# Opening transfers joined: xT with two heads' weights, both rotary tables, constants with vectors

## What was changed

`a_w1` is placed behind `a_w0` in the packed array, so that `xT` and both heads' weights are 3 KB side by side in each row: one transfer of 384 KB into a tile `first` takes the place of three. The two rotary tables come in one transfer of 256 KB, now second on SyncE's queue, and signal one semaphore; `const` and `vec` come in one of 205 KB, now second on ScalarE's queue. `aw_part(1)` is the third issue of SyncE, where it was the sixth.

```diff
@@ -59,7 +59,7 @@
 N_EXP = 2 * FF + FT
 
 PACKED = (
-    ("xT", S), ("a_w0", S), ("ctx_tok", CT * D), ("a_rope", 2 * S), ("a_w1", S), ("const", N_CONST), ("vec", N_VEC),
+    ("xT", S), ("a_w0", S), ("a_w1", S), ("a_rope", 2 * S), ("ctx_tok", CT * D), ("const", N_CONST), ("vec", N_VEC),
     ("a_w2", 512), ("a_w3", 512), ("a_w4", 512), ("a_wvo0", 1024), ("a_wvo1", 1024),
     ("x_w", 3072), ("x_cos", SC), ("x_sin", SC), ("x_tok", S), ("rows", 3 * D), ("x_wo", 1024), ("f_wqk", 1024),
     ("f_wv", D), ("f_wo", D), ("gate_w", E),
@@ -116,11 +116,11 @@
 
 
     idle = sb("idle", [P, 512], BF16)
-    const = sb("const", [P, N_CONST])
+    consts = sb("consts", [P, N_CONST + N_VEC])
+    const, vec = consts[:, 0:N_CONST], consts[:, N_CONST:N_CONST + N_VEC]
     ident = const[:, C_ID:C_ID + P]
     ident16 = sb("ident16", [P, P], BF16)
     mask16 = sb("mask16", [P, 4, P], BF16)
-    vec = sb("vec", [P, N_VEC])
     qk_bias = sb("qk_bias", [P, 2, FG])
     low_bias = sb("low_bias", [P, 2, FG])
     euler = sb("euler", [P, 1])
@@ -136,7 +136,8 @@
     norm = sb("norm", [P, NT, D])
     ctx_tok = sb("ctx_tok", [P, CT, D])
 
-    xT = sb("xT", [P, S])
+    first = sb("first", [P, 3 * S])
+    xT = first[:, 0:S]
     cT = sb("cT", [P, SC])
     cT_hi, cT_lo = sb("cT_hi", [P, SC], F32R), sb("cT_lo", [P, SC], F32R)
     lT = sb("lT", [P, S])
@@ -202,9 +203,8 @@
     y_out = sb("y_out", [P, 1, D])
 
 
-    in_const, in_xT, in_cos, in_sin, in_ctx, in_vec, in_xtok, in_cs = sems(
-        "in_const in_xT in_cos in_sin in_ctx in_vec in_xtok in_cs")
-    in_aw = [sem(f"in_aw{c}") for c in range(5)]
+    in_const, in_xT, in_rope, in_ctx, in_xtok, in_cs = sems("in_const in_xT in_rope in_ctx in_xtok in_cs")
+    in_aw = [sem(f"in_aw{c}") for c in range(3)]
     in_xw = [sem(f"in_xw{c}") for c in range(4)]
     in_wvo = [sem(f"in_wvo{g}") for g in range(2)]
     in_late, in_ex, out_done = sems("in_late in_ex out_done")
@@ -359,14 +359,11 @@
 
         @block.sync
         def _(sp):
-            sp.dma_start(xT[:], packed(a, "xT")).then_inc(in_xT, 16)
-
-            def aw_head(u):
-                cs = slice(u * 256, u * 256 + 256)
-                sp.dma_start(aw[:, cs], packed(a, f"a_w{u}")).then_inc(in_aw[u], 16)
+            sp.dma_start(first[:], packed(a, "xT", 0, 3 * S)).then_inc(in_xT, 16)
+            sp.dma_start(a_rope.rearrange("p j n -> p (j n)"), packed(a, "a_rope")).then_inc(in_rope, 16)
 
             def aw_part(c):
-                sp.dma_start(aw[:, c * 512:(c + 1) * 512], packed(a, f"a_w{c + 1}")).then_inc(in_aw[c + 1], 16)
+                sp.dma_start(aw[:, c * 512:(c + 1) * 512], packed(a, f"a_w{c + 1}")).then_inc(in_aw[c - 1], 16)
 
             def xw_part(c):
                 cs = slice(c * 512, c * 512 + 512)
@@ -375,10 +372,6 @@
             def wvo_part(g):
                 sp.dma_start(arena_a[:, 2048 + 1024 * g:3072 + 1024 * g], packed(a, f"a_wvo{g}")).then_inc(in_wvo[g], 16)
 
-            aw_head(0)
-            aw_head(1)
-            sp.dma_start(const[:], packed(a, "const")).then_inc(in_const, 16)
-            sp.dma_start(vec[:], packed(a, "vec")).then_inc(in_vec, 16)
             aw_part(1)
             wvo_part(0)
             xw_part(0)
@@ -472,13 +465,15 @@
             def head_rows(u):
 
                 pe.wait_ge(in_xT, 16)
-                pe.wait_ge(in_aw[u if u < 2 else u // 2 + 1], 16)
+                if u >= 2:
+                    pe.wait_ge(in_aw[u // 2 - 1], 16)
                 earlier = [v for v in range(u) if ROWS_BANK[v] == ROWS_BANK[u]]
                 if earlier:
                     pe.wait_ge(a_rot, earlier[-1] + 1)
                 for j in range(2):
                     ws = slice(u * 256 + j * P, u * 256 + j * P + P)
-                    last = pe.matmul(PS[:, ROWS_BANK[u], j * S:(j + 1) * S], aw[:, ws], xT[:], start=True, stop=True)
+                    w = aw[:, ws] if u >= 2 else first[:, S + ws.start:S + ws.stop]
+                    last = pe.matmul(PS[:, ROWS_BANK[u], j * S:(j + 1) * S], w, xT, start=True, stop=True)
                 last.then_inc(a_qk, 1)
 
             head_rows(0)
@@ -779,8 +774,7 @@
 
 
             act.dma_start(ctx_tok[:].rearrange("p t d -> p (t d)"), packed(a, "ctx_tok")).then_inc(in_ctx, 16)
-            act.dma_start(a_rope[:, 0, :], packed(a, "a_rope", 0, S)).then_inc(in_cos, 16)
-            act.dma_start(a_rope[:, 1, :], packed(a, "a_rope", S, 2 * S)).then_inc(in_sin, 16)
+            act.dma_start(consts[:], packed(a, "const", 0, N_CONST + N_VEC)).then_inc(in_const, 16)
             act.wait_ge(p_half, 1)
             act.activation(warm[:], half[:], ACT.Exp).then_inc(p_warm, 1)
 
@@ -822,7 +816,7 @@
                 act.activation(ctx_tok[:, t, :], ctx_tok[:, t, :], ACT.Identity, bias=c_shift[:, t:t + 1],
                                scale=ln_c.r[:, t:t + 1]).then_inc(ln_c.out, 1)
             act.wait_ge(c_T, 1)
-            act.wait_ge(in_vec, 16)
+            act.wait_ge(in_const, 16)
             act.activation(cT[:], bank(CB), ACT.Identity, bias=vec[:, V_CTX + 1:V_CTX + 2],
                            scale=vec[:, V_CTX:V_CTX + 1]).then_inc(c_act, 1)
             act.wait_ge(c_act, 1)
@@ -987,13 +981,12 @@
                 u = k
                 if u < AH:
                     dve.wait_ge(a_qk, u + 1)
-                    dve.wait_ge(in_cos, 16)
+                    dve.wait_ge(in_rope, 16)
                     wait(dve, a_S, u - 1)
                     raw = bank(ROWS_BANK[u])
                     both = "p (w n) -> p w n"
                     dve.tensor_tensor(rot[:, u % 2, 0, :].rearrange(both, w=2), raw.rearrange(both, w=2),
                                       a_rope[:, 0, :].unsqueeze(1).to_broadcast([P, 2, S]), ALU.mult)
-                    dve.wait_ge(in_sin, 16)
                     for r in range(2):
                         to, fr = slice(64 * r, 64 * r + 64), slice(64 - 64 * r, 128 - 64 * r)
                         last = dve.tensor_tensor(rot[to, u % 2, 1, :].rearrange(both, w=2),
@@ -1253,7 +1246,7 @@
                         pool.wait_ge(x_s2, 2 * s + m + 1)
                         pool.tensor_tensor(xs[:, n % 2, hs, :], xs[:, n % 2, hs, :], xs_b[:, hs, :], ALU.add)\
                             .then_inc(x_s1, 1)
-            pool.wait_ge(in_vec, 16)
+            pool.wait_ge(in_const, 16)
             pool.wait_ge(in_late, LATE)
 
             pool.tensor_scalar(f_wqk[:, 0:FG * P], f_wqk[:, 0:FG * P], FD ** -0.5, None, ALU.mult).then_inc(f_wq, 1)
```

## What the kernel has to compute

```python
def attn(x, wq, wk, wv, wo):                 # 8 heads of 128, causal, rotary
    q = rope(einsum('bim,mhd->bhid', x, wq))
    k = rope(einsum('bim,mhd->bhid', x, wk))
    v = einsum('bim,mhd->bhid', x, wv)
    p = softmax(einsum('bhid,bhjd->bhij', q, k) / 128 - 1e30 * mask)
    return einsum('bhid,hdm->bim', einsum('bhij,bhjd->bhid', p, v), wo)

def xattn(lat, ctx, cos, sin, ..., Wq, Wkv, Wo, bo):   # 16 heads of 64
    lat, ctx = layer_norm(lat), layer_norm(ctx)        # with gain and shift
    q, (k, v) = lat @ Wq, split(ctx @ Wkv)
    p = softmax(clip(q @ apply_rope(k, cos, sin).T / 8, -11, 11))
    return (p @ v) @ Wo + bo

def ffn(x, ...):      # causal attention of 16 heads of 8, then top-2 of 8 experts of 512
    x = x + attention(layer_norm(x))
    return x + moe(layer_norm(x))

x = layernorm(x + attn(x, ...))
x = layernorm(x + xattn(x, ctx_1024, ...))
x = layernorm(x + ffn(x, ...))
```

## Baseline

| | us |
|---|---|
| median of 3 runs | 140.25 |
| lowest, highest | 139.91, 140.31 |
| the profiled execution | 140.24 |
| its span on the slowest core (core 3) | 138.5 |
| spans of the 8 cores | 137.4 to 138.5 |
| granted TensorE clock of the cores | 0.992 to 1.000 |

### Profiler output for the unedited kernel

The page is one execution under the profiler, slowest core; times in us unless marked ns, Lnnn a source line. Parts: engine busy times, 40 slices in busy tenths (PEclk is TensorE's granted clock), DMA queues, the critical chain, the costliest instruction groups (busy, mean ns, idle before and its releaser), DMA issues.

```text
span 138.5 us, 3059 instructions; the slowest of 8 cores (137.4 to 138.5 us)
## 1 busy us (share of the span) xinstructions
PE 126.6 (91%) x1172; PEld 91.1 (66%) x1172; DVE 85.6 (62%) x188; ACT 70.9 (51%) x177; POOL 75.5 (55%) x73
## 2 busy tenths in 40 slices
PE   6967989999999989999999999978989999999980
PEld 2436768997788766567657756644745565799970
DVE  0475898978867765428868867575299763343232
ACT  3042967564874448543552450400598875465640
POOL 2316564999999698899699599934100001110001
PEclk9999999999999999999999999999999999999998
DMA  4999999400000589960000000000000000000000
GB/s 115 171 268 268 311 310 304 156 5 2 0 0 5 121 259 316 290 233 2 5 2 5 0 5 0 0 5 0 0 0 0 5 5 0 5 0 0 0 0 19
DMA packets 5214, 11.04 MB, mean 80 GB/s; under 512 B 840, under 2 KB 2256, under 8 KB 5200
## 3 DMA queue, kind: packets, MB, share of 16 engines
q1 hardware_dynamic: 4768, 10.33, 25.2%
q10 hardware_dynamic: 432, 0.52, 1.6%
HBM read 10.79 MB, written 0.07 MB: 78 GB/s over the span
## 4 chain that ended last, share of the span: by engine, by line
PE 52%; issue 13%; DVE 12%; POOL 8%; ACT 6%; DMA 6%; SPq 2%; POOLq 0%; DVEq 0%; ACTq 0%
PE PS L573 7%; PE PS L616 7%; DMA arena_a<-in_pack 6%; PE PS L513 4%; DVE xrd L1040 4%; PE PS L629 3%; POOL kT L1199 3%; POOL kT L1197 3%; PE PS L481 3%; PE PS L470 2%; PE PS L461 2%; PE PS L503 2%; ACT f_hi L907 2%; DVE arena_x L1036 2%; ACT arena_x L916 2%
## 5 line engine op out<-in xcount | busy, mean ns | idle before, releaser
L886 ACT ACTIVATE arena_x<-PS 128x1024 f32<-128x1024 f32 x16 | 15.5, 1024 | 16.7 <-PE PS L573 16.7
L1036 DVE TENSOR_SCALAR arena_x<-arena_x 128x1024 f32<-128x1024 f32 x16 | 15.3, 979 | 10.6 <-ACT arena_x L886 10.6
L573 PE MATMUL PS<-qS,kT 32*128 32x256 f32 x256 | 16.1, 387 | 0.7 <-POOL kT L1199 0.3
L616 PE MATMUL PS<-arena_x,xv 128*32 128x256 f32 x256 | 15.4, 381 | 0.4 <-DVE arena_x L1036 0.4
L573 PEld LDWEIGHTS PS<-qS,kT 32*128 32x128 f32 x256 | 12.6, 184 | 4.2 <-issue 3.1
L115 PE MATMUL PS<-idle 128*128 128x512 bf16 x44 | 12.0, 415 | 1.3 <-POOL idle L1202 1.3
L1216 POOL TENSOR_TENSOR arena_a<-arena_a 128x512 f32<-128x512 f32 x8 | 10.2, 1277 | 5.2 <-DVE arena_a L999 5.2
L616 PEld LDWEIGHTS PS<-arena_x,xv 128*32 128x32 f32 x256 | 8.0, 110 | 6.6 <-DVE arena_x L1036 1.2
L1249 POOL TENSOR_TENSOR xs<-arena_x 128x512 f32<-128x512 f32 x8 | 11.3, 1432 | 0.6 <-DVE arena_x L1036 0.6
L954 ACT ACTIVATE k_t<-PS,arena_a 128x128 f32<-128x128 f32 x32 | 9.1, 365 | 5.0 <-PE PS L755 5.0
L1249 POOL TENSOR_TENSOR xs_b<-arena_x 128x512 f32<-128x512 f32 x6 | 9.7, 1631 | 3.5 <-DVE arena_x L1036 3.5
(11 more groups left out here) (177 smaller groups left out, 289.8 us busy)
## 6 DMA issues: line engine op xcount, KB each, us to landing
arena_a<-in_experts SPq DMA_DIRECT2D x8, 514.0 KB, 9.8
arena_a<-in_pack SPq DMA_DIRECT2D x2, 512.0 KB, 9.5
arena_x<-in_pack SPq DMA_DIRECT2D x4, 256.0 KB, 10.7
arena_a<-in_pack SPq DMA_DIRECT2D x3, 256.0 KB, 9.1
xwq<-in_pack SPq DMA_DIRECT2D x1, 512.0 KB
x_wo<-in_pack SPq DMA_DIRECT2D x1, 512.0 KB
f_wqk<-in_pack SPq DMA_DIRECT2D x1, 512.0 KB
ctx_tok<-in_pack ACTq DMA_DIRECT2D x1, 256.0 KB, 3.3
```

The costliest lines, as they stand in the source:

```text
L573: last = pe.matmul(PS[:, SB + i, c * S:(c + 1) * S], kT[r, n, part, ks], qS[r, n % 2, part * S:(part + 1) * S], start=(part == 0), stop=(p ...
L616: last = pe.matmul(PS[32 * i:32 * i + 32, out_bank(n), part * S:(part + 1) * S], xv[:, 2 * j + c, 4 * n + i, part, :], xp[:, s % 2, i, c, ...
L886: act.activation(xp[:, s % 2, 2 * m:2 * m + 2, :, :].rearrange("p i c n -> p (i c n)"), PS[:, SB + 2 * m:SB + 2 * m + 2, :].rearrange("p a ...
L1036: dve.tensor_scalar(p, p, CLIP_LO, CLIP_HI, ALU.max, ALU.min).then_inc(x_clip, 1)
```

## Forecast, written ahead of the run

Arriving data was taken to bound the kernel until about 18 us, with the rotation as second limit. First scores moving from 12.46 to about 11.7 us gave 140.25 - 0.75 = 139.5 us, range 138.8 to 140.4.

## Measured

The kernel needs nearly the same time, 0.43% more.

| | before | after |
|---|---|---|
| median, us | 140.18 | 140.60 |
| ratio (95% interval) | | 1.0043 (1.0022 to 1.0064) |
| the profiled execution, us | 140.24 | 140.5 |
| spans of its 8 cores, us | 137.4 to 138.5 | 137.3 to 138.7 |
| slowest core of that execution | core 3 | cores 0 and 2 |

The kernel became slower by 0.43% (0.22 to 0.64%, that is 0.3 to 0.9 us). The ratio is no quotient of the two medians, which lie 0.42 us apart. One of the ten executions of the changed kernel, of 158.21 us, had four cores at granted clocks of 0.81 to 0.83 and stays out of the ratio.

A forecast was written before the change was run, and what follows sets the result against it.

The forecast's parts named there:

- Data bounds the opening, and the opening decides: Arriving data bounds the kernel until about 18 us; then TensorE, almost without a gap, carries the scores' 0.75 us along.
- The weights of heads 2 and 3 come 1 us earlier: Transfer issued after two others, not five, with larger rows: weights land at about 10.0 us, 1 us earlier.
- Some 230 GB/s early, where 185: DMA engines at 3 to 6 us: larger rows raise the rate from 185 GB/s to some 230 GB/s.
- What the weights are worth: Earlier weights make TensorE ready for the first scores at about 11.5 us; the scores move from 12.46 to about 11.7.
- the rotation behind: Second limit before the first scores: VectorE's 0.69 + 1.39 us for head 0, then GpSimd's 1.27 us.
- The table whole at 8.2 us: Joined rotary table, needed whole before the first product, expected at 8.2 us, where the sine half ended a wait at 8.50.
- The sum behind the term: From the table to the first scores: 8.2 + 2.1 + 1.3 gives 11.6 to 11.7 us.
- Head 0's rows don't gain, and the 384 KB are there: TensorE comes to head 0's rows from its warm-up at 6.40 us, and the joined 384 KB should be there.
- What was only hinted at: Within the way to a slower kernel: the 384 KB share the engines with `ctx_tok` and land at 7.5 us.
- The strongest way to the other side: 384 KB land at 7.5, table at 9.5, rotation ends at 12.9, scores slip half a microsecond: 140.8 us; chance of slower 0.12.

## Review

### Why the prediction was wrong

The forecast was 139.5 us, faster by 0.5%, in a range of 138.8 to 140.4; the kernel takes 140.60 us, slower by 0.43% (interval 0.22 to 0.64%).

**The main cause.** Both rotary tables now come as one transfer of 256 KB behind one of 384 KB, and VectorE's first product of head 0 needs all of it. Before, that product needed only the cosine half, which landed at 6.8 us (mean of 8 cores); the whole table lands at 8.3 us in the mean, and at 9.1 on the slowest core. Before, the product began 0.03 us after head 0's rows were there; in the changed kernel it begins 0.46 us after them, and on the slowest core at 9.18 us where 8.61 was the latest. VectorE (2.1 us), GpSimd (1.3 us) and the first scores follow with 0.2 us of hand-offs, and the end of each core is those scores' start plus 126 us. With the table alone put back into two transfers in the same place the kernel took 140.33 us, a ratio of 1.0014 (0.9999 to 1.0029) against the 1.0043 of the change, with a mean delay of 0.20 us. The difference of the two ratios is 0.29%, estimated from their intervals 0.03 to 0.55%, so most of the loss goes with the joined table, within a wide interval. In the kernel before, the wait for the whole table alone, with all transfers as they were, made the mean core 0.26 us longer over all timed executions (give or take 0.08).

**Data bounds the opening, and the opening decides.** The forecast said that TensorE carries any gain or loss of the first scores to the end. This held: in the profiled executions of the two kernels and of six variants of them, a core's span less the start of its first scores was 125.9 to 126.2 us on 63 of 64 cores.

**The weights of heads 2 and 3 come 1 us earlier.** They were expected at about 10.0 us where 10.96, and for the slowest core this was right: they land at 9.9 us at the latest. In the mean of the cores they gain less, 10.1 to 9.4 us.

**Some 230 GB/s early, where 185.** This was right in the mean and wrong for the cores that decide. From 3 to 6 us the eight cores moved 192 GB/s in the mean before and 231 after; but cores 0, 2, 5 and 7 moved 185 to 219 and the other four 250 to 274. The slowest core is one of the first four.

**What the weights are worth.** Here the forecast failed first: it booked 1 us for them, cut to 0.75 by the rotation behind. It read one core, the slowest, where they came 1.07 us after all else was ready. On five of the other seven cores of that same execution they cost nothing, and GpSimd's sum released the scores; the mean over the cores was 0.23 us, and that much was gained. But the slowest core counts: had the weights cost nothing anywhere, the core whose warm-up ended last would have been the slowest, with its first scores at 12.19 us in place of 12.46. So at most 0.27 us could be had from them.

**The table whole at 8.2 us.** This is the term that turned the sign. It was right in the mean (8.3 us) and 0.9 us off on the slowest core, where the table landed at 9.08 us. The queues did move more (1,611 KB by 9 us on that core; 1,521 KB on the slowest core before), but the 384 KB were the first of them and the table came behind. The sum behind the term was short too: from the table's 8.2 us to the scores' 11.6 to 11.7 it counted the engines' work alone, 3.4 us, where the traces have 3.7 us from the landing to the first scores (9.08 to 12.76), hand-offs included. And a table at 8.2 us on every core would not have brought the gain either: on one core the statistics on `ctx_tok` kept VectorE until 8.84 us, and its first scores started at 12.42, against 12.46 for the latest before.

**Head 0's rows don't gain, and the 384 KB are there.** The rows start at 6.88 us on average, 6.89 before. The 384 KB were not there on two cores: TensorE's first weight load waited for them for 0.40 and 0.28 us, till 7.19 and 7.33 us. The table and `ctx_tok` came later still there, so this cost nothing more.

**What was only hinted at.** `ctx_tok` shares the DMA engines with the 384 KB. It came at 4.08 to 5.49 us before and at 5.05 to 7.50 in the changed kernel, and VectorE's statistics on it (1.4 us in all) stand ahead of the rotation in its program. With the 384 KB again in three transfers it was back at 4.03 to 5.29 us, but the kernel took 140.67 us, since the table was late all the same (8.7 us in the mean). With only the 384 KB joined and all else as before, the kernel took 140.53 us, a ratio of 1.0019 (1.0001 to 1.0037). There four cores were late, and on three of them VectorE went from the statistics straight into the product; on the fourth, the slowest, the cosine half landed 0.1 us after their end. The cost there was that of `ctx_tok`, hardly of the table. In the changed kernel the statistics end at 8.76 us on the slowest core, 0.4 us before the product starts; they are the limit right behind the table. By the Trainium skill, page "DMA: Bandwidth & Descriptors", section "Queues, rings and completion order", each DMA engine takes turns between the queues that have work, a whole packet at a time. The trace agrees as far as it can: the 384 KB and the 256 KB of `ctx_tok`, 128 rows each, land within 0.2 us of each other on every core, and against rows of 3 KB ScalarE's rows of 2 KB land up to 2 us later than against rows of 1 KB. How much an engine takes in one turn isn't shown by these runs.

**The strongest way to the other side.** The outcome had been named as the way to a slower kernel, in kind and nearly in size: the 384 KB at 7.5 us (measured 7.15 on the slowest core), the table at 9.5 (9.08), the scores half a microsecond later (0.30), 140.8 us (140.60). It had been given a chance of 0.12.

**What stays open.** Whether the table is late for its size or only for what is issued ahead of it isn't settled: joined in its old place, second on ScalarE's queue, with three transfers of 128 KB on SyncE's, it was in time on all cores (140.21 us, ratio 1.0009, 0.9993 to 1.0026); in the same place beside the 384 KB it was late on seven (141.04 us, 1.0053, 1.0030 to 1.0077). This speaks for the company, but the second kernel differs in the place of the constants too. How the loss divides between the wait for the whole table and the late `ctx_tok` isn't measured either: both are seen in the traces, and they come on the same cores.

### What to carry to other kernels

Joining transfers saves issues and, here, moved more bytes per microsecond (231 GB/s in place of 192 from 3 to 6 us), but the first byte of a joined transfer can be used only when its last is there; before joining, list who waits for each piece and how much of the work on the first piece hides the flight of the second. Where eight cores run the same program, read the term you want to shorten on all of them: the slowest core's limit can be that core's alone, and the second slowest core says how much there is to gain. In an opening where transfers bound the work, the piece that the longest chain needs goes first and in the smallest parts that this chain can use, and a consumer that stands ahead of it in program order (here the statistics on `ctx_tok`) must not be made late. That is advice drawn from the delays seen here, and not shown: none of these kernels was faster than the one before.

### What the runs showed of the hardware that was not expected

The 16 idle matmuls at the start end at very different times on the cores of one execution: at 6.25 to 7.71 us in the kernel before (their ends are modelled), with the same program; head 0's rows start at 6.26 to 7.54 us. The weight loads of the idle matmuls on core 3, and then on core 6 (timeline, PEld):

```profile
3.85 0.15 PEld L115 LDWEIGHTS PS<-idle 128*128 128x128 bf16 x1 [0.28 <-issue]
4.17 1.61 PEld L115 LDWEIGHTS PS<-idle 128*128 128x128 bf16 x8 [0.17 <-issue]
```

```profile
6.42 0.15 PEld L115 LDWEIGHTS PS<-idle 128*128 128x128 bf16 x1 [0.27 <-issue]
6.84 0.37 PEld L115 LDWEIGHTS PS<-idle 128*128 128x128 bf16 x2 [0.28 <-issue]
```

They start 0.43 us apart at first, 512 columns at 1.2 GHz, and about 0.21 us apart from 4.2 us on in the one core and from 6.8 us on in the other: the clock rises at a moment of its own on each core, after TensorE has been busy since 1.32 us on both. The granted clock in the profile's rows reads 1.00 all through, so only the spacing tells. The Trainium skill, page "TensorE: Matmul & The Clock Gate", section "Wait — 56ns, not 53.3ns?", has 426.7 ns and 215.7 ns from start to start of such matmuls at the two levels; the trace agrees. This spread of 1.3 us in the start of head 0's rows is larger than the whole effect of the change, and shows why a single core's start is weak ground for a forecast of half a microsecond.

Two levels of arrival were seen for `ctx_tok` in every kernel with the 384 KB joined (in the one with only that: four cores at 4.90 to 5.59, four at 7.18 to 7.41 us), on different cores from kernel to kernel. They are not any four cores. In the profiled execution of each of the four kernels it is one core of each pair 0-1, 2-3, 4-5 and 6-7:

| kernel | cores with the later `ctx_tok` | later than the pair's other core by, us |
|---|---|---|
| the change | 0, 2, 5, 7 | 1.7 to 2.1 |
| the same with the table in two halves | 0, 2, 5, 6 | 0.8 to 2.0 |
| the same with the queues' second transfers exchanged | 1, 3, 5, 7 | 1.2 to 1.7 |
| the kernel before with only the 384 KB joined | 1, 3, 4, 7 | 1.8 to 2.3 |

By 6 us of the changed kernel core 2, one of the later ones, had moved 3 x (54 + 194) = 744 KB, and its partner, core 3, 3 x (80 + 274) = 1,062 KB. With the small transfers the cores of a pair differ too, by 0.4 to 1.3 us in `ctx_tok` in the kernel before. What the two cores of a pair share, and what picks the one that comes first, isn't shown by these runs. For a kernel whose time is that of the slowest core it means that a gain seen on one core can be missing on its partner.
